# Joint key and value projection, three copies moved from VectorE to ScalarE, and a new split of filter iterations in the fusion part of an image and text kernel

### What does this kernel compute?

```python
u = sigmoid(o / 0.5)
for _ in range(10):                                  # image filter, 8 images
    q = max(q - 0.5 * (dy(u) * vf1 + dx(u) * vf0), 0)
    Tq = div(vf1 * q, vf0 * q)
    u = sigmoid((o - Tq) / 0.5)
img = (o - Tq) / 0.5

h = emb[tokens] + pos                                # text, 4 layers, 16 heads
for l in range(4):
    h = ln(h + attention(h)); h = ln(h + relu(h @ W1 + b1) @ W2 + b2)

h = concat([img, h], axis=1)                         # 8 x 384 x 256
x = layernorm(h)
q, k, v = x @ Wq.T + bq, x @ Wk.T + bk, x @ Wv.T + bv        # 256, 64, 64 columns
s = q @ k.T / sqrt(32), masked to the last 64 positions; the sink joins the softmax
h = h + softmax(s) @ v @ Wo.T + bo
y = relu(layernorm(h) @ W_fc.T) ** 2 @ W_proj.T
h = h + spikes(y) / 5                                # five steps, five thresholds on y
```

### What does the change do?

- Keys and values of both heads come out of one projection with 128 output columns (`wkv_f`). Before, the keys of each head were projected four times over into 128 columns, and the values in six windows of 128 rows each. ScalarE adds the bias and writes the keys twice (64 partitions each) and the values once, transposed (`vT_f`); TensorE turns the values back in six transposes, and ScalarE copies them to `v_f`.
- ScalarE copies the text rows, scales the normalised rows (`norm_x`, as scale and shift, which GpSimd makes) and copies the values. VectorE did these three before; only the first element's text rows and scaling stay on VectorE.
- The eight last filter iterations are split over fusion steps 0 to 4 as 2, 1, 2, 1, 2, in place of 2, 2, 2, 2.
- The pieces of the fusion steps stand in another order on every engine; steps 5 to 7 have an order of their own (`fuse_late`).

```diff
+FUSE_ITERS = [2, 1, 2, 1, 2, 0, 0, 0]
+FUSE_MID = 4
...
             def scale_x(n):
-                scale_tiles(s["f_stat_x"], s["f_eps_x"], n, mv_x, var_eps_x, rstd_x, s["f_rstd_x"])
+                pool.wait_ge(s["f_stat_x"], n + 1)
+                if n:
+                    pool.wait_ge(s["f_xn"], n)
+                pool.tensor_tensor(var_eps_x[:], mv_x[:, :, 1], eps_c[:, 0:TT], ALU.add).then_inc(s["f_eps_x"], 1)
+                pool.tensor_tensor(neg_mean_x[:], mv_x[:, :, 0], minus[:], ALU.mult).then_inc(s["f_eps_x"], 1)
+                pool.wait_ge(s["f_eps_x"], 2 * n + 2)
+                pool.tensor_tensor(rstd_x[:], var_eps_x[:], pow_half[:, 0:TT], ALU.pow).then_inc(s["f_rstd_x"], 1)
+                pool.wait_ge(s["f_rstd_x"], n + 1)
+                pool.tensor_tensor(shift_x[:], neg_mean_x[:], rstd_x[:], ALU.mult).then_inc(s["f_shift_x"], 1)
...
             def fuse_keys(n):
                 pe_.wait_ge(s["f_xnT"], n + 1)
-                for m in range(FKV):
-                    for c in range(KC):
-                        last = mm(quad[2 + m][:, 0:TOK], wk_f[:, c, m], xnT[:, c, WIN:], start=(c == 0), stop=(c == KC - 1))
+                for c in range(KC):
+                    last = mm(quad[2][:, 0:TOK], wkv_f[:, c], xnT[:, c], start=(c == 0), stop=(c == KC - 1))
                 last.then_inc(s["f_k_ps"], 1)
...
             def fuse_values(n):
-                pe_.wait_ge(s["f_k"], n + 1)
+                pe_.wait_ge(s["f_vT"], n + 1)
                 for w in range(2 * TT):
-                    for c in range(KC):
-                        last = mm(quad[3][:, 64 * w:64 * w + 64], xnT[:, c, WIN * w:WIN * w + P], wv_f[:, c], start=(c == 0), stop=(c == KC - 1))
+                    last = tr(quad[3][:, 64 * w:64 * w + 64], vT_f[64:, WIN * w:WIN * w + P], ident[64:, 64:])
                 last.then_inc(s["f_v_ps"], 1)
...
+            def fuse_step(n, it, its):
+                if its > 0:
+                    rows_below(it)
                 turn_x2(n - 1)
                 tile_scores(n, 0)
...
+                fuse_out(n, 0)
+                fuse_out(n, 2)
+                fuse_out(n, 1)
+                turn_x(n + 1)
+                ff_out(n - 1, 2, range(3, 4))
+                fuse_keys(n + 1)
+                fuse_queries(n + 1)
+                fuse_values(n + 1)
+
+            def fuse_late(n):
+                turn_x2(n - 1)
+                tile_scores(n, 0)
...
+                if n + 1 < B:
+                    fuse_keys(n + 1)
                 ff_out(n - 1, 2, range(0, 1))
                 if n + 1 < B:
-                    turn_x(n + 1)
-                ff_out(n - 1, 2, range(1, 3))
+                    fuse_queries(n + 1)
+                ff_out(n - 1, 2, range(1, 4))
                 if n + 1 < B:
-                    fuse_keys(n + 1)
-                ff_out(n - 1, 2, range(3, 4))
-                if n + 1 < B:
-                    fuse_queries(n + 1)
                     fuse_values(n + 1)
...
+            def copy_text(n):
+                act.wait_ge(s["h_ready"], 4 + BLOCKS - PAIRS + n // 2 + 1)
+                if n >= 2:
+                    act.wait_ge(s["f_y"], n - 1)
+                A(x[:, n % 2, 2], h[:, n], ACT.Copy).then_inc(s["f_xt"], 1)
+
+            def norm_x(n):
+                act.wait_ge(s["f_shift_x"], n + 1)
+                act.wait_ge(s["f_xnT_ps"], n)
+                for t in range(TT):
+                    last = A(xn[:, t], x[:, n % 2, t], ACT.Identity, scale=rstd_x[:, t:t + 1], bias=shift_x[:, t:t + 1])
+                last.then_inc(s["f_xn"], 1)
+
+            def window_values(n):
+                act.wait_ge(s["f_v_ps"], n + 1)
+                if n:
+                    act.wait_ge(s["f_o"], 2 * TT * n)
+                A(v_f[:].rearrange("p w j k -> p (w j) k")[:, :, 0:HD], quad[3][:, 0:64 * 2 * TT].rearrange("p (w k) -> p w k", k=HD), ACT.Copy).then_inc(s["f_v"], 1)
...
             def keys_biased(n):
                 act.wait_ge(s["f_k_ps"], n + 1)
-                for m in range(FKV):
-                    last = A(kT_f[:, m, WIN:], quad[2 + m][:, 0:TOK], ACT.Identity, bias=bk_f[:, m:m + 1])
+                for hb in range(2):
+                    last = A(kT_f[64 * hb:64 * hb + 64, WIN:], quad[2][0:64, 0:TOK], ACT.Identity, bias=bkv_f[0:64])
                 last.then_inc(s["f_k"], 1)
+
+            def values_in(n):
+                act.wait_ge(s["f_k_ps"], n + 1)
+                A(vT_f[64:, WIN:], quad[2][64:, 0:TOK], ACT.Identity, bias=bkv_f[64:]).then_inc(s["f_vT"], 1)
...
+                values_in(n + 1)
+                keys_biased(n + 1)
+                queries_biased(n + 1)
+                window_values(n + 1)
...
-            def norm_x(n):
-                dve.wait_ge(s["f_stat_x"], n + 1)
-                dve.wait_ge(s["f_rstd_x"], n + 1)
-                if n:
-                    dve.wait_ge(s["f_xnT_ps"], n)
-                norm_rows(x[:, n % 2], xn, mv_x, rstd_x, s["f_xn"])
-
-            def values_biased(n):
-                dve.wait_ge(s["f_v_ps"], n + 1)
-                tt(v_f[:, :, :, 0:HD], quad[3][:, 0:64 * 2 * TT].rearrange("p (w j k) -> p w j k", w=2 * TT, j=FKV),
-                   bv_f[:].rearrange("p (j k) -> p j k", j=FKV).unsqueeze(1).to_broadcast([P, 2 * TT, FKV, HD]), ALU.add).then_inc(s["f_v"], 1)
```

More of the change, by code:

```diff
@@ L65 @@
 TEXT_ITERS = ITERS_IN_BLOCK * BLOCKS
-assert TEXT_ITERS >= ITERS * (PAIRS - 1) and SLOTS * PAIRS // 2 - TEXT_ITERS <= ITERS_IN_BLOCK * 5
+FUSE_ITERS = [2, 1, 2, 1, 2, 0, 0, 0]
+FUSE_MID = 4
+assert TEXT_ITERS >= ITERS * (PAIRS - 1) and TEXT_ITERS + sum(FUSE_ITERS) == ITERS * PAIRS and sum(FUSE_ITERS[:5]) == sum(FUSE_ITERS)
 def build(nc, d, out):
@@ L393, in _ @@
             const(pool.memset(v_f[:, :, :, HD:], 1.0))
-            for t in (xnT[:, :, 0:WIN], kT_f[:, :, 0:WIN]):
+            for t in (vT_f[:, 0:WIN], kT_f[:, 0:WIN]):
                 const(pool.memset(t, 0.0))
+            const(pool.memset(minus[:], -1.0))
             assert c == N_CONST_ALL
@@ L450, in _ @@
             fuse_first()
-            for n in range(1, B):
+            for n in range(1, FUSE_MID + 1):
                 fuse_step(n)
+            for n in range(FUSE_MID + 1, B):
+                fuse_late(n)
         @block.tensor
@@ L738, in tile_scores @@
                                 at = P * t + WIN * half
-                                last = mm(quad[hb][WIN * half:WIN * half + WIN, to:to + P], qz[rows, r, c, at:at + WIN], kT_f[rows, c, at:at + P],
+                                last = mm(quad[hb][WIN * half:WIN * half + WIN, to:to + P], qz[rows, c, r, at:at + WIN], kT_f[rows, at:at + P],
                                           start=False, stop=(c == FKV - 1 and r == 1), skip_group_check=True)
@@ L831, in fuse_first @@
                 tile_turn(0, 1, 1)
+                ff2(LAST, range(1, 4))
                 tile_attend(0, 1, 0)
+                ff2(LAST, range(4, 5))
                 tile_attend(0, 1, 1)
-                rows_below(TEXT_ITERS + 1)
                 tile_turn(0, 2, 0)
-                ff2(LAST, range(1, 2))
+                ff2(LAST, range(5, 6))
+                tile_turn(0, 2, 1)
                 tile_attend(0, 2, 0)
-                tile_turn(0, 2, 1)
-                ff2(LAST, range(2, 3))
@@ L840, in fuse_first @@
                 tile_attend(0, 2, 1)
-                ff2(LAST, range(3, 5))
+                rows_above(TEXT_ITERS + 1)
+                ff2(LAST, range(6, 7))
                 turn_o(0)
-                ff2(LAST, range(5, 6))
+                ff2(LAST, range(7, 8))
+                fuse_out(0, 1)
+                fuse_out(0, 2)
                 turn_x(1)
-                ff2(LAST, range(6, 7))
                 fuse_out(0, 0)
-                fuse_out(0, 2)
-                fuse_out(0, 1)
-                ff2(LAST, range(7, 8))
@@ L874, in fuse_step @@
                 ff_out(n - 1, 0, range(0, 1))
-                if it < SLOTS * PAIRS // 2:
-                    rows_above(it)
-                ff_in(n - 1, 6)
-                tile_turn(n, 2, 0)
+                tile_attend(n, 0, 0)
+                ff_in(n - 1, 6)
+                ff_out(n - 1, 0, range(1, 2))
+                tile_attend(n, 0, 1)
+                if its > 0:
+                    rows_above(it)
+                tile_turn(n, 1, 0)
+                ff_in(n - 1, 7)
+                tile_scores(n, 2)
@@ new lines, in fuse_step @@
+                ff_out(n - 1, 0, range(2, 3))
+                tile_turn(n, 1, 1)
+                ff_out(n - 1, 0, range(3, 4))
+                if its > 1:
+                    rows_below(it + 1)
+                tile_attend(n, 1, 0)
+                ff_out(n - 1, 1, range(0, 1))
+                tile_attend(n, 1, 1)
+                ff_out(n - 1, 1, range(1, 2))
+                tile_turn(n, 2, 0)
+                ff_out(n - 1, 1, range(2, 3))
+                tile_attend(n, 2, 0)
+                ff_out(n - 1, 1, range(3, 4))
@@ new lines, in fuse_step @@
```

(149 more changed lines are left out.)

225 lines of the change are left out of this document (109 added, 116 removed).

### What did one profiled run look like?

How to read it: one execution, slowest core, us unless ns; L and a number is a source line. 1 busy time by engine, 2 the same in 40 slices (tenths; PEclk the granted TensorE clock), 3 DMA queues, 4 the chain that set the end, 5 groups by cost and what they waited for, 6 DMA issues and landing times.

```text
span 1093.0 us, 18757 instructions
## 1 busy us (share of the span) xinstructions
PE 983.3 (90%) x7168; PEld 748.8 (69%) x7168; DVE 903.6 (83%) x1318; ACT 633.3 (58%) x2097; POOL 98.2 (9%) x149
## 2 busy tenths in 40 slices
PE   3689989989999988988998897879999999999997
PEld 2467777767777776776776775656666767777765
DVE  4999999999999999999999998659999963543442
ACT  2666766766766666676676664426454454735533
POOL 6100000000000000001000011010000010000000
PEclk9699999999999999999999999979999999999999
DMA  7500000200000200000200000000000010000000
GB/s 172 228 1 2 1 30 11 85 13 1 2 30 10 79 1 20 1 30 10 98 1 1 20 1 1 1 10 1 25 1 25 4 41 11 16 25 2 15 1 29
DMA packets 13690, 28.89 MB, mean 26 GB/s; under 512 B 2721, under 2 KB 9249, under 8 KB 12321
## 3 DMA queue, kind: packets, MB, share of 16 engines
q1 hardware_dynamic: 13216, 26.64, 7.2%
q0 software_dynamic: 384, 1.05, 0.5%
HBM read 22.44 MB, written 5.24 MB: 25 GB/s over the span
## 4 chain that ended last, share of the span: by engine, by line
PE 53%; DVE 34%; ACT 6%; issue 4%; POOL 1%; DMA 1%; SPq 0%; POOLq 0%; ACTq 0%; DVEq 0%
PE ps_t L587 10%; PE ps_t L596 8%; PE ps_t L792 5%; PE ps_s L485 4%; DVE neg_max L1446 3%; PE ps_m L803 3%; PE ps_s L536 2%; DVE f L1418 2%; PE ps_t L546 2%; PE ps_t L492 2%; DVE f L1440 2%; ACT hidT L1026 2%; DVE f L1422 2%; DVE f L1421 2%; DVE f L1410 2%
## 5 line engine op out<-in xcount | busy, mean ns | idle before, releaser
L960 ACT ACTIVATE prob<-ps_s,neg_max 128x128 f32<-128x128 f32 x512 | 180.6, 380 | 52.2 <-DVE neg_max L1446 52.2
L587 PE MATMUL ps_t<-hT_f,w 128*128 128x256 f32 x512 | 141.2, 423 | 34.4 <-ACT hT_f L972 17.8
L587 PEld LDWEIGHTS ps_t<-hT_f,w 128*128 128x128 f32 x512 | 100.3, 206 | 62.5 <-ACT hidT L1026 24.7
L596 PE MATMUL ps_t<-w,hidT 128*128 128x256 f32 x512 | 125.7, 383 | 0.0
L968 ACT ACTIVATE probT<-ps_t 128x512 f32<-128x512 f32 x128 | 77.3, 604 | 82.3 <-PE ps_t L546 51.0
L960 ACT ACTIVATION_READ_ACCUMULATOR prob<-ps_s,neg_max 128x1 f32 x512 | 112.9, 220 | 0.0
L596 PEld LDWEIGHTS ps_t<-w,hidT 128*128 128x128 f32 x512 | 90.9, 190 | 12.0 <-issue 3.0
L792 PE MATMUL ps_t<-km,w_fc 128*128 128x384 f32 x256 | 93.0, 499 | 1.0 <-ACT km L1134 1.0
L1026 ACT ACTIVATE hidT<-ps_t,b 128x256 f32<-128x256 f32 x128 | 55.0, 492 | 59.5 <-PE ps_t L587 59.5
L546 PE MATMUL ps_t<-ident,prob 128*128 128x128 f32 x512 | 81.9, 284 | 5.5 <-ACT prob L960 3.2
L546 PEld LDWEIGHTS ps_t<-ident,prob 128*128 128x128 f32 x512 | 64.0, 147 | 28.9 <-issue 12.4
(11 more groups left out here) (171 smaller groups left out, 1968.0 us busy)
## 6 DMA issues: line engine op xcount, KB each, us to landing
w<-in_w SPq DMA_DIRECT2D x8, 1024.0 KB, 4.9
w_attn<-in_w_attn SPq DMA_DIRECT2D x4, 768.0 KB, 4.5
out<-w SPq DMA_DIRECT2D x7, 384.0 KB, 2.4
o_all<-in_o SPq DMA_DIRECT2D x4, 512.0 KB, 10.1
filtered<-f_out SPq DMA_DIRECT2D x4, 512.0 KB, 2.6
x<-filtered SPq DMA_DIRECT2D x8, 256.0 KB, 2.7
vf<-in_vf SPq DMA_DIRECT2D x4, 256.0 KB
w_attn<-in_w_attn SPq DMA_DIRECT2D x4, 256.0 KB, 3.0
```

The lines of the kernel that those rows point to most:

```text
L587: last = mm(ps_t[:, 0, D * (m % 2):D * (m % 2) + D], w1[:, c, P * m:P * m + P], hT_f[:, c], start=(c == 0), stop=(c == KC - 1))
L596: last = mm(ps_t[:, 0, D * t:D * t + D], hidT[:, m, P * t:P * t + P], w2[:, m], start=False, stop=(m == MC - 1), skip_group_check=True)
L960: last = A(prob[:, n % 2, hh], ps_s[n % 2][:, hh], ACT.Exp, scale=-1.0, bias=neg_max[:, n % 2, hh:hh + 1], accum_out=den)
```

### How fast was the old version?

| | |
|---|---|
| time, median of 3 runs | 1094.4 us (1092.45 to 1096.61) |
| profiled execution, its own time | 1094.98 us |
| span of the profile | 1093.0 us, granted TensorE clock 0.968 on average |
| PE busy | 983.3 us (90%) |
| DVE busy | 903.6 us (83%) |
| ACT busy | 633.3 us (58%) |
| POOL busy | 98.2 us (9%) |
| chain that ended last | PE 53%, DVE 34%, ACT 6%, issue 4% |

### What did the forecast say?

The prediction took TensorE to bound fusion steps without filter iterations and VectorE those with two; step estimates summed to 319.5 us against 342, a gain of some 22 us, giving 1072 us, range 1063 to 1082.

### Did it help?

Run time went down by 2.6%.

The kernel after takes 1064.7 us (median of 4 runs, 1061.8 to 1067.3), against 1093.4 us for the kernel before in the same set of runs: ratio 0.9735, 95% interval 0.9698 to 0.9771, so 28.7 us less. Run again later, unchanged, it took 1062.9 us beside 1094.4 us, ratio 0.9715 (0.9686 to 0.9744). The profiled execution took 1065.17 us, its span is 1063.4 us.

A forecast was written before the change was run, and what follows sets the result against it.

The forecast's parts named there:

- TensorE bounds the late steps: Fusion steps without filter iterations: TensorE busy 45.4 of 45.7 us; about 3.3 us of its work leave, giving 43 us each.
- VectorE bounds the steps with two iterations, and one iteration falls under TensorE's bound: Early fusion steps: with two iterations VectorE needs about 46.5 us, steps 2 and 4 about 48.5; step 3 about 45.5.
- Step 0 barely moves, step 1 takes 48 us, "partly a low clock": Start of the fusion: first step barely moves; step 1 about 48 us, from 55.7 before, which was partly a low clock.
- The tail barely moves: End of the kernel, behind the fusion steps: its time should barely move.
- The strongest rival: Every fusion step: ScalarE's in-order scaling, biased copies and values exposed 4 to 5 us, about 1101 us; chance of slower 0.02.
- The 2 to 3 us of waiting: End of the early fusion steps: less TensorE work covers ScalarE's biased copies, so 2 to 3 us of waiting allowed.

### Why was the prediction mostly right, and which step missed?

The kernel went from 1093.4 to 1064.7 us; forecast were 1072 us, within 1063 to 1082. The time lies near the lower end of that range: 28.7 us were gained where some 22 were forecast.

**Main cause.** The largest part is TensorE work removed from the fusion steps by the joint projection: with that work put back and all else kept, the kernel took 1084.4 us, 19.7 more than after the change (that kernel carries about 0.6 us a step more than was removed, as the six transposes stay). Next come the relief of VectorE (both the old split of iterations and the old place of the three copies restored: 1073.2 us beside 1062.9, 10.3 more) and the new order at the end of fusion step 0 (made alone in the kernel before: 0.9927 of its time, 8 us less, 95% interval 3.6 to 12.3). The three sum to about 38 us, more than the 28.7 of the whole: in a step with two iterations both engines are nearly full (TensorE busy for 44.8 and VectorE for 46.8 of 48.9 us), so undoing either relief alone makes the step longer, and the parts are not additive.

Counted along one path they do add up. With both reliefs of VectorE undone, the kernel was still 21.2 us faster than the kernel before (1073.2 and 1094.4 us). Less the 8 us of step 0's order, some 13 us are left for the removed TensorE work together with the other new orders, an estimate as uncertain as those 8 us; with the 10.3 us of VectorE's relief this makes the 31.5 us by which the kernel after led in that set of runs. Little of it lies in the steps that VectorE bounds: with its reliefs undone, steps 1 to 3 took 151.6 us in all, against 152.4 before the change. What the new order in steps 1 to 7 is worth by itself, no run shows.

**TensorE bounds the late steps (those without filter iterations), 3.3 us of its work leave each of them: right in mechanism.** The forecast was 43 us a step. A late step fell from 45.7 to 43.2 us, with TensorE's busy time falling from 45.4 to 42.5. With the work put back the step took 46.5.

**VectorE bounds the steps with two iterations, and one iteration falls under TensorE's bound: right.** The forecast was 48.5 and 45.5 us. From one turn to the next (the turning of the second normalised rows, TensorE's first piece of a step) steps 2 and 4 took 48.9 with VectorE busy for 46.8, step 3 took 45.7. Step 4 got two iterations that it did not have: with the old split restored alone it took 45.5 us, so they cost it 3.4, while steps 1 and 3, with one less each, took 44.4 and 45.7 in place of 48.3 and 48.9. Undone alone, the split costs 4.3 us and the moved copies 6.6 between the first turn and the last.

**Step 0 barely moves, step 1 takes 48 us, "partly a low clock": the step that missed.** The forecast put the new order of the pieces at nothing and left 2.5 us of excess in step 1 (48 against 45.5 for step 3, which has one iteration as well). Marked by residual sums, step 1 went from 55.7 to 43.6 us, 4.4 less than forecast. The residual sum of step 0 did stay (714.2 and 715.0 us), but the larger part of the excess behind it was a wait. In the kernel before, TensorE's halo product stood behind the queries, VectorE waited for it and only then did the text's last layer norm, and TensorE waited for that norm: 4.65 us of standstill. The granted clock was 0.64 between 720 and 732 us, so that the queries took 4.98 us in place of 2.60. With step 0's order changed alone, the standstill was gone, values and queries ran at full clock, and the time from the fusion's first turned rows to the turn behind the queries fell from 78.1 to 69.8 us, about 5 of it by the standstill and 3.3 by the clock. The clock had been low ahead of the standstill already (0.50, that is 1.2 of 2.4 GHz, from 720 to 724 us), so the standstill did not bring it down; whether the new order or chance kept it up stays open. The forecast saw the low clock in the table by steps and took it as a given; the rows to read were the chain of waits through that stretch and VectorE's order beside it. This is what the Trainium skill, Perfetto Trace Analysis, section Optimization Strategy, asks for: find the gaps on the engine of interest and which semaphore it waits on. The trace agrees, with the qualification that the profile put this wait of 4.65 us down to nobody ("issue"), and it was VectorE's timeline that told.

**The tail barely moves: not contradicted.** The part behind the last turn took 31.0 us before and 28.9 after. But with step 0's order changed alone, which leaves the tail's code as it was, it took 29.3, and a later execution of the kernel after took 30.6, so this difference cannot be put down to the change.

**The strongest rival, ScalarE's queue exposed at each step for 4 to 5 us: it did not come.** Waits of TensorE from 721 to 1035 us, kernel after (sum, times, longest):

```profile
PE ps_t L705 <- DVE xn L1706: 5.3, 4, 1.8
PE ps_s L705 <- DVE km L1736: 2.9, 2, 1.4
PE ps_s L747 <- ACT qz L1230: 1.5, 2, 0.7
```

ScalarE's queries (the third line) hold TensorE up for 1.5 us in seven steps; in the steps of the kernel before it was 3.8. The 2 to 3 us of waiting that the forecast allowed at the end of the early steps, for ScalarE's biased copies, came neither in that place nor in that size: the larger wait (the first line) is for VectorE's normalised rows in front of a turn, 1.2 and 1.8 us behind steps 2 and 4, none behind steps 1 and 3. Step 3 came out near its 45.5 us partly by luck: TensorE was busy for 44.1 us of it, more than the 43 forecast for a step without iterations, and stood still for less.

**A cost that was not foreseen.** At the entry to the fusion the removed work had covered a wait. TensorE's timeline of the kernel before (L720 value products, L706 queries), and of the kernel after (L736 transposes of the values, L724 queries; a bracket is the idle time before a piece and what ended it):

```profile
658.60 2.89 PE L720 MATMUL ps_s<-wv_f,xnT 128*128 128x64 f32 x24 [0.20 <-ACT kT_f L1155]
661.33 2.80 PE L706 MATMUL ps_s<-xnT,wq_f 128*128 128x384 f32 x8
```

```profile
659.79 0.58 PE L736 MATMUL ps_s<-ident,vT_f 64*128 64x64 f32 x6 [1.22 <-ACT vT_f L1241]
...
662.81 5.46 PE L724 MATMUL ps_s<-xnT,wq_f 128*128 128x384 f32 x8 [2.44 <-DVE attnT L1597]
```

The queries now wait 2.44 us for the last text block on VectorE and then take 5.46 us, in a stretch (660 to 670 us) with a granted clock of 0.66, where they took 2.80 at full clock. The wait of 2.4 us stands in all five traces that have the joint projection and none of the old work, and it is gone with the old work put back. ScalarE starts on the queries 14.0 us after the first turned rows, 10.5 before the change; in a later execution of the same kernel it was 11.8, so the loss is 1.4 to 3.5 us, and the rest of step 0 makes up for it. What brings the low clock stays open: with the work put back, and without that wait, it was 0.66 there too.

### What carries over to other kernels?

Where two engines are both nearly full in a step, read what each would need alone after the change: relief of one of them is worth only as much as the other has left, and here the parts measured one at a time added up to 38 us for a whole of 28.7. A low granted clock in a table by steps can hide a wait in the same stretch: look for standstills before the excess is put down to the clock, and follow them through the fixed order of each engine, since pieces placed last on two engines can make each wait for the other. And when single executions differ by more than the effect, measure from a mark behind the common code.

### What did the hardware show that was not expected?

The common text code ended at times 7.5 us apart in executions that ran practically the same program up to there (first write of xnT at 646.8 to 654.3 us), which is as much as the split or the moved copies are worth; the granted clock went with it. Over the first 646 us it was 0.98 in the three executions in which that code ended by 647.5 us, and 0.96 or 0.97 in the five in which it ended at 652.0 us or later. The time of a whole execution goes with its mean clock as well: six executions of the kernel after, on one chip, took from 1060.0 us at a clock of 0.976 up to 1067.6 us at 0.967. The Trainium skill, TensorE: Matmul & The Clock Gate, section What's actually happening, says that the number of matmuls that run at the lower rate at a kernel's start differs from run to run of one kernel. The traces agree in kind: over the first 60 us the granted clock was 0.83 in two of the eight executions and 0.86 in the other six.
